# Scores ahead of the turning, and the high part behind the first exponential, in three slots of an attention loop

**Profiler page.** One profiled execution on the slowest core, in us unless ns is written; L12 is line 12 of the kernel. 1 busy time (PEld: TensorE's weight loads), 2 busy tenths in 40 slices (PEclk: granted clock), 3 DMA queues, 4 the chain that ended last, 5 costly groups with the idle time before them and its releaser, 6 DMA issues.

```text
span 331.5 us, 5192 instructions
## 1 busy us (share of the span) xinstructions
PE 317.1 (96%) x1866; PEld 293.4 (89%) x1866; DVE 260.7 (79%) x454; ACT 172.6 (52%) x284; POOL 171.1 (52%) x177
## 2 busy tenths in 40 slices
PE   4899999999999999999999999999999999999992
PEld 3799998888999999999999999999997878888760
DVE  4999999878477777956999377989889853768686
ACT  2834553242333345554333688988999753414620
POOL 5695686767677575700088546544977450200004
PEclk9999999999999999999999999999999999999998
DMA  7879545684937658497333452233235100000005
GB/s 261 307 249 350 217 128 190 150 298 77 316 116 166 240 149 240 117 341 262 124 127 125 128 179 71 73 113 111 87 90 175 65 0 2 0 0 1 2 2 190
DMA packets 28312, 48.37 MB, mean 146 GB/s; under 512 B 13712, under 2 KB 18688, under 8 KB 28288
## 3 DMA queue, kind: packets, MB, share of 16 engines
q1 hardware_dynamic: 23984, 40.92, 38.7%
q10 hardware_dynamic: 2096, 4.72, 4.5%
q0 software_dynamic: 2208, 2.42, 2.7%
HBM read 38.58 MB, written 3.96 MB: 128 GB/s over the span
## 4 chain that ended last, share of the span: by engine, by line
PE 86%; DVE 8%; ACT 3%; issue 1%; DMA 1%; DVEq 0%; ACTq 0%
PE psum L516 23%; PE psum L517 23%; PE psum L518 23%; PE psum L646 5%; PE psum L621 2%; PE psum L620 2%; DVE pT_lo L1263 2%; PE psum L661 1%; PE psum L660 1%; PE psum L787 1%; DVE probs L1135 1%; PE psum L811 1%; ACT probs L907 1%; DVE ffn_out L1437 1%; DMA rows<-x_rows 1%
## 5 line engine op out<-in xcount | busy, mean ns | idle before, releaser
L841 ACT ACTIVATE w_hi<-raw 128x1024 fp32r<-128x1024 f32 x56 | 58.6, 1055 | 17.7 <-PE psum L518 15.8
L458 POOL DMA_INDIRECT layer<-staged x48 | 53.1, 1105 | 26.0 <-DMA layer<-staged 9.9
L422 POOL TENSOR_TENSOR w_lo<-raw,w_hi 128x1024 fp32r<-128x1024 f32 x20 | 50.4, 2528 | 29.1 <-ACT w_hi L841 27.5
L518 PE MATMUL psum<-xT_hi,w_lo 128*128 128x384 f32 x184 | 61.8, 336 | 0.0
L516 PE MATMUL psum<-xT_hi,w_hi 128*128 128x384 f32 x184 | 61.8, 336 | 0.0
L517 PE MATMUL psum<-xT_lo,w_hi 128*128 128x384 f32 x184 | 61.8, 336 | 0.0
L1041 DVE TENSOR_TENSOR w_lo<-raw,w_hi 128x1024 fp32r<-128x1024 f32 x36 | 45.9, 1278 | 7.1 <-ACT w_hi L841 6.8
L484 POOL TENSOR_SCALAR probs<-probs,row_inv 128x384 f32<-128x384 f32 x48 | 27.3, 585 | 33.4 <-DVE row_inv L1142 33.4
L894 ACT ACTIVATE yT_hi<-psum,bias 128x384 fp32r<-128x384 f32 x24 | 14.0, 581 | 57.0 <-PE psum L518 54.8
L516 PE MATMUL psum<-yT_hi,w_hi 128*128 128x384 f32 x128 | 43.1, 337 | 0.0
L518 PE MATMUL psum<-yT_hi,w_lo 128*128 128x384 f32 x128 | 43.0, 336 | 0.0
(11 more groups left out here) (186 smaller groups left out, 675.9 us busy)
## 6 DMA issues: line engine op xcount, KB each, us to landing
raw<-weights SPq DMA_DIRECT2D x56, 512.0 KB, 4.3
ffn_raw<-w_gate_up ACTq DMA_DIRECT2D x6, 512.0 KB, 4.9
layer<-picked SPq DMA_DIRECT2D x3, 576.0 KB, 8.1
rows<-x_rows SPq DMA_DIRECT2D x3, 512.0 KB, 4.0
k_hi<-k_hi SPq DMA_DIRECT2D x16, 96.0 KB, 2.2
k_lo<-k_lo SPq DMA_DIRECT2D x16, 96.0 KB, 2.1
ffn_raw<-w_down ACTq DMA_DIRECT2D x4, 352.0 KB, 6.0
out_rows<-rows SPq DMA_DIRECT2D x5, 256.0 KB, 2.0
```

The lines of the kernel that those rows point to most:

```text
L422: pool.tensor_tensor(w_lo[:, r, :], raw[r][:], w_hi[:, r, :].bitcast(F32), ALU.subtract) \
L458: pool.indirect_dma_start(layers[g], bass.IndirectOffsetOnAxis(ap=staged[b][:, 0, g:g + 1], axis=0), staged[b][:, 1, g:g + 1], None).then_ ...
L518: return pe.matmul(out_ap, a_lo, b_hi, start=False, stop=last)
L841: act.activation(w_hi[:, r, :], raw[r][:], ACT.Copy).then_inc(hi_split, 1)
```

**Timings so far.**

| what | number |
|---|---|
| time, median of 3 runs (lowest to highest) | 333.24 us (333.12 to 333.67) |
| the profiled execution's own time | 333.24 us |
| its span in the trace | 331.5 us |
| TensorE busy | 317.1 us, 96% |
| VectorE busy | 260.7 us, 79% |
| ScalarE busy | 172.6 us, 52% |
| GpSimd busy | 171.1 us, 52% |
| exponentials (L907), 48 of 128x384 | mean 606 ns |
| pT_lo (L1263), 16 of 128x1152 | mean 1353 ns |
| chain that ended last, TensorE's share | 86% |

**Task.**

```python
q2 = (q @ wiq.T + biq).reshape(N, H, D).transpose(1, 0, 2)      # k2, v2 alike
scores = jnp.einsum('hnd,hmd->hnm', q2, k2) * scale + mask[None]
attn = jax.nn.softmax(scores, axis=-1)
out = jnp.einsum('hnm,hmd->hnd', attn, v2)
out = out.transpose(1, 0, 2).reshape(N, OUT_F)
return out @ wo.T + bo
```

**Patch.** In slots 11, 12 and 13 TensorE makes the scores of head s+2 before the turning of head s instead of after it. ScalarE in these slots takes the exponential of the first row tile of head s+2 before it takes `pT_hi` of head s; the other two tiles stay behind it. VectorE's and GpSimd's order is the same.

```diff
+        SCORES_FIRST = range(11, HEADS - 2)
...
                 for k in FIRST_ROWS_IN_SLOT.get(s, ()):
                     first_rows(k)
+                if s in SCORES_FIRST:
+                    scores(s + 2)
                 turn_probs(s)
-                if s + 2 < HEADS:
+                if s + 2 < HEADS and s not in SCORES_FIRST:
                     scores(s + 2)
                 if s:
                     values(s - 1)
...
-            def exponentials(h):
+            def exponentials(h, tiles=range(NT)):
                 b = h % 2
-                for m in range(NT):
+                for m in tiles:
                     act.wait_ge(scored, NT * h + m + 1)
...
+                if s in SCORES_FIRST:
+                    exponentials(s + 2, range(1))
                 probs_head(s)
                 if s + 2 < HEADS:
-                    exponentials(s + 2)
+                    exponentials(s + 2, range(s in SCORES_FIRST, NT))
                 if s:
                     output_head(s - 1)
```

**Effect.** Change in run time: +0.87%.

| | before | changed |
|---|---|---|
| time, median of 6 runs each (lowest to highest) | 333.38 us (333.12 to 333.67) | 336.26 us (335.99 to 336.63) |
| ratio, with its 95% interval | | 1.0087 (1.0076 to 1.0098) |
| the profiled execution's own time, span | 333.24, 331.5 us | 336.28, 334.5 us |

The account below looks back on a forecast made before the run. TensorE and, almost level, the loop turning, pT_hi, pT_lo, next turning hold the kernel. Turning 11 later by 0.42 us, three loops adding 0.59, 0.60 and 0.60, and a 0.46 us hold make 2.7 us: 335.9 us, 8 in 10 for 335.0 to 336.5.

Parts of the forecast that it names:

- What the change does to the loop: Slots 11 to 13: pT_hi waits for the first maximum and exponential, so the loop takes about 5.03 us against 4.44.
- the moved scores let the first maximum start no earlier than the end of the turning: Maxima of head s+2 overwrite what turning s reads, so nothing is released before 1.23 us; VectorE gains at most 0.35 us.
- The size of a loop: Turning 1.23, first maximum 0.58, exponential 0.63, pT_hi 1.17, pT_lo to next turning 1.41: about 5.03 us.
- The extra hold of 0.46 us in slot 12 by the two-step output tail: Slot 12: head 10's tail ends about 1.7 us after the turning began, holding the first maximum another 0.46 us.
- Turning 11 later by 0.42 us: Ahead of turning 11, 1.03 us of scores go into a gap of 0.61 us issue to issue, delaying it 0.42 us.
- TensorE's work fits with room, and nothing is given back: TensorE's 4.0 to 4.3 us between turnings fits the new loop; afterwards it works without a pause, so no loss is recovered.
- The rival, 332.2 us: pT_hi costs nothing, having slack before pT_lo; scores fill three gaps, giving 332.2 us; faster by over 0.2% had chance 0.04.
- The three gaps: The gaps of 0.6, 0.6 and 0.1 us that the scores would fill in the 332.2 us case.

**Why the prediction was right.**

The forecast was 335.9 us (335.0 to 336.5), slower; 336.26 us was measured, 2.9 us more than before. Below, a loop is the time from the start of one turning of probabilities on TensorE to the start of the next, and the output tail is VectorE's part of taking the values of head s-2 out. The points of the forecast, one by one:

**What the change does to the loop: right, and the main cause.** The forecast said that the loop from turning to turning (turning, `pT_hi`, `pT_lo`, next turning) would get the first maximum and the first exponential put into it, because ScalarE now takes `pT_hi` only after them. Before, ScalarE started `pT_hi` 1.23 us after turning 12 began (1.37 us in slot 11) and VectorE did its three maxima beside it. In the changed kernel `pT_hi` starts 2.62 to 2.70 us after the turning began, VectorE then idles for 0.84 to 0.98 us until it is there, and the loops grow from 4.44, 4.44 and 4.43 us to 5.20, 5.25 and 5.26 us. With ScalarE's new order alone, the scores left in their old place, the kernel took 336.41 us against 333.30, the whole loss; with the moved scores alone it took 333.92 us. With a second exponential ahead of `pT_hi` the loops grew by another 0.60, 0.48 and 0.60 us. So the cause is that an exponential stands ahead of `pT_hi` in ScalarE's queue, on the loop that empties the banks of the turned probabilities. No run gave the turnings other banks, so what the same order would cost with more of them isn't known.

The Trainium skill, in "Perfetto Trace Analysis", section "Optimization Strategy", tells the reader to take the gaps on the engine of interest and to find what blocks it. In this trace the gaps stand ahead of the turnings on TensorE (3.2 us in four waits, before 1.2 us) and name `pT_lo`, and one step further back `pT_lo` names `pT_hi`. The same section says that a gap that repeats can mean too few buffers. Here that holds of the banks in one sense, since each turning waits for its banks to be emptied, but a third buffer for the probabilities, which are not in those banks, took only 0.4 us off; what opened the gap was the order on ScalarE.

**That the moved scores let the first maximum start no earlier than the end of the turning, a gain of at most 0.35 us: right in the sum, incomplete in its reason.** Against the kernel with ScalarE's new order alone the first maximum starts 0.30, 0.10 and 0.23 us earlier. The forecast said that the maxima wait for the turning anyway, as they overwrite what it reads. They do, for 0.20 us in slot 11 and 0.34 us in slot 13. But with a third buffer, which took that wait away, the first maximum moved by no more than that: it stands in VectorE's queue behind the output tail of head s-2, which waits for ScalarE. The wait that was named hid a second one right behind it.

**The size of a loop: 0.17 us too small in slot 11 and 0.23 us in slot 13.** The forecast had 5.03 us (its terms add up to 5.02). The two larger missing pieces are the first maximum, which starts 1.29 us (slot 11) and 1.35 us (slot 13) after the turning began, not 1.23, and the step from the start of the exponential to the start of `pT_hi`, 0.73 us and not 0.63.

**The extra hold of 0.46 us in slot 12 by the two-step output tail: the term that was mis-sized.** The tail does hold the first maximum, but only to 1.48 us after the turning began and not to 1.69 us, so that loop is 5.25 us and not 5.49. The forecast took the end of the tail at about 1.7 us and gives no working for it. What the trace shows is that ScalarE's two last exponentials start 1.03 us after `pT_hi` (256.87 against 255.84), before it has ended, and follow each other without a gap; the tail waits for the output read behind them, and its last step starts 0.89 us after turning 12 began (259.31 against 258.42). This miss and the last nearly cancel, by luck: the three loops were forecast at 15.55 us and came to 15.71 us.

**Turning 11 later by 0.42 us: right.** The six score matmuls start at 252.16 us and the turning follows them 1.06 us later, at 253.22, 0.62 us later than before, of which 0.20 us were there ahead of the slot.

**TensorE's work fits with room, and nothing is given back: right for this kernel.** The delay at turning 15 was 3.02 us and the spans differ by 3.0 us. It fits only because the loop had become so long. With the moved scores alone, where the loop of slot 12 would have been about 4.5 us, TensorE waited 0.52 us for the output tail of head 10 ahead of the values of head 11, then had the values, part of the output projection and the scores to do, and was the late one: that loop took 5.13 us, for 4.44 before. The forecast had not seen that the scores used to cover this wait.

**The rival, 332.2 us, in which the scores fill the gaps and `pT_hi` has slack.** `pT_hi` has slack when it comes first, about 0.63 us in slot 12 of the kernel before (it would allow `pT_lo` at 2.4 us into the loop, and the maxima allow it at 3.03); the changed kernel starts it later by 1.47 us there. And even with ScalarE's old order the moved scores did not gain: 333.92 us against 333.30. The three gaps that the forecast named for this rival add up to 1.3 us, which would have given 331.9 us and not 332.2.

**What to carry to other kernels.**

In a loop in which one engine refills banks that two others empty, ask of every instruction that is moved ahead of the emptying how long it waits and runs: here a 0.6 us exponential, which could start only 0.7 to 0.9 us after the turning ended, cost 0.8 us in each of three loops, though its engine was busy for only 52% of the span. Work that seems to stand in the way, like the scores behind the turning, may be what covers another wait; look at what would stand in its place. And when a wait is taken away, look for the one right behind it in the queue before a gain is counted.

**What the runs showed of the hardware.**

From the start of the first exponential to the start of `pT_hi` it takes 0.73 us in slots 11 and 13 and 0.62 us in slot 12, in the changed kernel, and the same within 0.02 us with the scores put back behind the turning and with a third buffer. Exponential after exponential takes 0.60 us. ScalarE's read of a head's values shows the same step in the changed kernel: it starts 0.60 us after the last exponential began for heads 10 and 12 and 0.72 us for head 11. In the kernel's text the values of an odd head are read from partition 64 on, and those of an even head and the turned probabilities from partition 0 on. The 0.1 us stands each time where ScalarE's read of PSUM starts at another partition than its last one did, and is absent where it starts at the same. That fits every case named here; no run varied it, so the cause of the 0.1 us isn't shown.
